# Graph convolution on one core: prologue re-ordered, loads moved into the loop, last quad of a turn taken tile by tile

## Chip, cores and metric

One core of a Trainium2 chip. The metric is the device time of one execution in microseconds. Engines: TensorE (PE, with its weight loads PEld), VectorE (DVE), ScalarE (ACT), GpSimd (POOL), and SyncE (SP), which issues plain transfers. DVEq and the like are an engine's sequencer: register loads, waits, branches.

## What is computed

One message-passing layer on 3,125 nodes of 128 features and 53,125 edges sorted by target, then a residual addition:

```python
h = jnp.maximum(_layernorm(x, axis=-1), 0.0)
y0, y1 = _fctp(x0, x1, node_attr, W_l10, W_l11)      # 128 -> 128, by blocks of 32
w = silu(lengths @ W_fc1 / sqrt(10)) @ W_fc2 / sqrt(100)   # lengths: edges x 10; w1..w4
x0s, x1s = y0[edge_src], y1[edge_src]
mid0a = w1 * x0s * ea0
mid0b = w4 * einsum('eum,em->eu', x1s, ea1) / sqrt(3)
mid1a = (w2 * x0s)[:, :, None] * ea1[:, None, :]
mid1b = w3[:, :, None] * x1s * ea0[:, None, :]
agg = segment_sum(concat([mid0a, mid0b, mid1a, mid1b]), edge_dst)
z0, z1 = _fctp(m0, m1, node_attr, W_l20, W_l21)      # m0, m1: the two parts of agg / 4
x = x + sin(pi/8) * self_connection(h) + cos(pi/8) * z
```

## The kernel before

Edges are worked in tiles of 128 and quads of four tiles: 104 quads, in 13 turns of 8 (`BODY`, step j). Everything is ordered by hand: each engine runs its own program and waits on semaphores.

**Prologue.** SP loads x in three parts, constants, indices, targets, weights, lengths (lines 290 to 310). VectorE takes each part's statistics (`statistics`, 503; three batches), variances, then the smallest and largest target of each quad (558, 559), their span (560) and two diagonal matrices of both (562), the scales of the normalisation (530), and the table (536). ScalarE centres (394) and applies ReLU (402) group by group; TensorE transposes (770) and maps by the weights (781). VectorE scales the result into `y_sb`, SP stores it as `y_table` in HBM (314). The first four quads don't read this table: GpSimd gathers rows of x itself for them (352), and they pass through the same steps as four early groups (`COL_GROUPS` 7 to 10), ended by `early_rows` (428). TensorE's product of the diagonals (802) broadcasts the quads' bases; it stands ahead of the early groups' transposes. From it VectorE works out the number of rounds (here one) and each quad's base column (575 to 589), then the targets' positions and the scaled weights (596 to 608). TensorE maps the nodes for the self-connection (816), VectorE adds that to x (640, the skip rows). Zeroing of the accumulator `agg` (128 partitions, 4 x 3,584 columns) is cut by `AGG_CUTS` over GpSimd (parts 0 and 3), VectorE (1) and ScalarE (2 and 4).

**Loop.** For the quads from the fifth on GpSimd gathers rows of `y_table`, one indirect DMA a tile, into 8 slots, four quads ahead of the slot in use (359): it needs the index copy of that quad (`idx_staged`, ScalarE, 387) and the slot's release (`y_free`, VectorE, 740). Of a turn's last quad only three tiles are gathered; the fourth is made on TensorE from one-hot matrices, which ScalarE builds out of source numbers (451), times the table (878): 31 gathers a turn. In step j TensorE runs FC2 of the next quad (834), FC1 of the one after (829), a part of the one-hot map, and then the aggregation: products times selectors, two groups of four matmuls (900, 904), after `prod_a_done` and `prod_b_done`. VectorE, in step j, loads the quad's base from SBUF into a register (714; at j=7 also two more values, 718 and 720, for what follows the loop), waits for FC2 and the gathers, multiplies by the edge weights in three operations (729, 732, 735), adds the quad before's sums to `agg` (662), releases the slot, and builds the next quad's selectors (615, four operations). At j=1 and 4 it copies 128 finished nodes out and clears them (674, 681); TensorE maps them (863, 868), VectorE adds them to the output (690), SP stores two such blocks a turn (330). ScalarE, in step j: SiLU of the next quad (439), index copy for seven quads ahead (387, also behind `y_free`), one-hot of the next part. After the loop the last sum, the last pair of blocks and its store (339) follow.

ScalarE's entry into the loop:

```python
            clear_agg(nc.scalar, 4)
            ...
            act.wait_ge(s_src, 16)
            one_hot(0, 0)
```

`one_hot` waits for `hot_read`, which TensorE raises at line 882, after its wait for all skip rows (855).

Of the kernel before, what the change touches and what calls it, by code (L numbers as in the profile page):

```python
# [37 lines left out]
P = 128  # L38
# [21 lines left out]
AGG_CUTS = (0, 24, 50, 76, 94)  # L60
LN_EPS = 1e-5
LEN_CUTS = (0, 2, 6, 10)
# [21 lines left out]
BATCHES = [(0, 4), (4, 8), (12, 13)]  # L84
# [25 lines left out]
def edge_conv_program(nc, x, consts, fc1_w, src_idx, src_rows, dst_tiles, dst_quads,  # L110
# [7 lines left out]
    with ctx:  # L118
# [74 lines left out]
        s_x = [sem(f"s_x{i}") for i in range(len(BATCHES))]  # L193
# [5 lines left out]
        s_dq = sem("s_dq")  # L199
        s_ea = sem("s_ea")  # L200
# [30 lines left out]
        gathered = [sem(f"gathered{j}") for j in range(SLOTS)]  # L231
# [58 lines left out]
        def _(sp):  # L290
            def load_x(i):
                c, n = BATCHES[i]
                sp.dma_start(x_sb[:, c:c + n, :], x_rows[:, c:c + n, :]).then_inc(s_x[i], 16)

            def load_lengths(i):
                cols = slice(LEN_CUTS[i] * QE, (LEN_CUTS + (TURNS + 1,))[i + 1] * QE)
                sp.dma_start(len_sb[:, cols], lengths[:, cols]).then_inc(s_len if i else s_len_first, 16)

            sp.sem_inc(s_out, 16)
            sp.dma_start(idx_sb[:, :], src_idx).then_inc(s_idx, 16)  # L300
# [8 lines left out]
            load_lengths(0)  # L309
# [26 lines left out]
            with nc.sync.Fori(0, PAIRS - first) as k:  # L336
                sp.wait_ge(flushed, (rounds * TURNS + k) * 2 + 4)
                c = last_pairs(first + k) * 2
                sp.dma_start(out_rows[:, bass.ds(c, 2), :],
                             out_sb[:, bass.ds(c, 2), :]).then_inc(s_out, 16)  # L340
                sp.wait_ge(s_out, stores * 16 + k * 16 + 16)
                sp.sem_inc(landed, 1)

        @block.gpsimd
        def _(pool):
# [10 lines left out]
            nc.gpsimd.memset(out_sb[:, 0:LEAD, :], 0.0).then_inc(s_blank, 1)  # L356
            clear_agg(nc.gpsimd, 3)

            def gather(j, step):
# [5 lines left out]
                for t in range(TQ if slot < SLOTS - 1 else TQ - 1):  # L365
# [3 lines left out]
                    ).then_inc(gathered[slot], 16)  # L369
# [12 lines left out]
        def _(act):  # L382
# [31 lines left out]

            for g in range(len(GROUPS)):
                centre(g)
                if g == STD_AT:
                    deviations(0, CHUNKS, 1)
# [3 lines left out]
            for g in range(len(GROUPS), len(COL_GROUPS)):  # L422
                centre(g)
# [25 lines left out]
            clear_agg(nc.scalar, 4)  # L449

            def one_hot(g, n):

                act.wait_ge(hot_read, n + 1)
                act.sem_inc(hot_begun, 1)
                lo, hi = HOT_CUTS[g], HOT_CUTS[g + 1]
                for c in range(lo, hi):
                    last = nc.scalar.activation(hot[:, g % 2, (c - lo) * P:(c - lo + 1) * P], src_sb[:, :],  # L457
                                                ACT.Abs, bias=node_neg[:, c:c + 1], scale=1.0)
                last.then_inc(hot_apart, 1)
                act.wait_ge(hot_apart, n + 1)  # L460
                both = hot[:, g % 2, 0:(hi - lo) * P]
                nc.scalar.activation(both, both, ACT.Relu, bias=1.0, scale=-1.0).then_inc(hot_made, 1)  # L462
# [6 lines left out]
            act.wait_ge(s_src, 16)  # L469
            one_hot(0, 0)  # L470
# [24 lines left out]
        def _(dve):  # L495
# [7 lines left out]
            def statistics(i):  # L503

                c, n = COL_BATCHES[i]
                if c < CHUNKS:
                    dve.wait_ge(s_x[i], 16)
# [41 lines left out]
            for i in range(nb):  # L549
                statistics(i)  # L550
            variances(0, CHUNKS)
# [454 lines left out]
```

## Time and profile before

| | us |
|---|---|
| median of three runs | 530.39 (530.2 to 530.96) |
| the profiled execution | 529.94 |
| its span in the trace | 528.1 |
| TensorE busy | 506.6 (96%) |
| GpSimd busy | 387.0 (73%) |
| VectorE busy | 364.1 (69%) |
| ScalarE busy | 261.5 (50%) |
| mean granted TensorE clock | 0.987 of full speed |

What lies around the span in the profiled execution is 1.84 us. All times of rows below are from the span's start. Matmuls are pipelined and their ends modelled, so a busy TensorE is not one at its peak. A releaser in brackets is the last event seen before the start; "issue" means that the profile shows none.

### The profile page before, as it was taken

The page shows a single profiled execution, that of the slowest core. Times are in us where ns is not written, and L with a number is a line of the kernel's source. Part 1 is how long each engine was busy: PE and PEld are TensorE (multiplying, and loading weights), DVE is VectorE, ACT ScalarE, POOL GpSimd, SP SyncE. Part 2 cuts the span into 40 slices and gives each one's busy share as a digit, 9 for nine tenths or more (in the row PEclk, how much of TensorE's full clock was granted, in tenths as well). Part 3 has the DMA queues.
Part 4 walks back from the last instruction along what each step waited for, and adds up shares of the span by engine and source line. Part 5 has one row for each costly group of instructions (what it writes and reads, how often), then busy time and mean ns, then how long its engine had stood idle before and what let it go on. Part 6 is the DMA issues. An engine that isn't in the chain of part 4 may idle for free.

```text
span 528.1 us, 12910 instructions
## 1 busy us (share of the span) xinstructions
PE 506.6 (96%) x3791; PEld 447.6 (85%) x3791; DVE 364.1 (69%) x1043; ACT 261.5 (50%) x708; POOL 387.0 (73%) x411
## 2 busy tenths in 40 slices
PE   7886999999999999999999999999999999999996
PEld 6875888888888888888899898898888887887885
DVE  6885767677777677776776767767666666666764
ACT  6875526446355265363553653644535426526522
POOL 7774777777777777777777777777777777777770
PEclk8997999999999999999999999999999999999999
DMA  9981222221221222222212222122222122222221
GB/s 255 258 344 32 56 67 55 55 65 50 60 62 52 58 61 59 60 55 55 65 50 60 61 53 69 50 59 60 55 55 65 50 60 60 54 58 61 53 56 30
DMA packets 26846, 38.82 MB, mean 74 GB/s; under 512 B 7229, under 2 KB 19389, under 8 KB 26453
## 3 DMA queue, kind: packets, MB, share of 16 engines
q0 software_dynamic: 12896, 26.44, 19.2%
q1 hardware_dynamic: 13941, 12.27, 7.3%
q8 instruction: 4, 0.07, 0.1%
q14 instruction: 5, 0.04, 0.0%
HBM read 35.21 MB, written 3.47 MB: 73 GB/s over the span
## 4 chain that ended last, share of the span: by engine, by line
PE 65%; POOL 20%; issue 8%; DVE 2%; DMA 2%; ACT 1%; DVEq 1%; POOLq 0%; ACTq 0%; SPq 0%
POOL y_src L366 18%; PE agg_ps L904 14%; PE w_ps L834 13%; PE fc_ps L829 12%; PE agg_ps L900 12%; PE win_ps L878 10%; POOL y_src L352 3%; PE flush_ps L868 2%; PE flush_ps L863 1%; DMA y_src<-x_dram,idx_sb 1%; DMA idx_sb<-src_idx_dram 1%; DMA y_src<-y_table,idx_now 0%; DVE prod L732 0%; ACT agg L285 0%; ACT y_src L433 0%
## 5 line engine op out<-in xcount | busy, mean ns | idle before, releaser
L366 POOL DMA_INDIRECT y_src<-y_table,idx_now x387 | 366.5, 947 | 123.2 <-issue 111.9
L439 ACT ACTIVATE h_sb<-fc_ps 128x512 f32<-128x512 f32 x105 | 62.7, 597 | 211.2 <-PE fc_ps L829 210.8
L615 DVE SCALAR_TENSOR_TENSOR sel<-agg_ps,dst_rel,ea_sb 128x168 f32<-128x168 f32 x416 | 134.4, 385 | 3.8
L900 PEld LDWEIGHTS agg_ps<-sel,prod 128*128 128x128 f32 x832 | 102.6, 192 | 22.5 <-issue 22.3
L834 PE MATMUL w_ps<-c_sb,h_sb 128*128 128x128 f32 x840 | 113.5, 278 | 5.1 <-ACT h_sb L439 5.1
L904 PE MATMUL agg_ps<-sel,prod 128*128 128x126 f32 x832 | 118.1, 285 | 0.0
L878 PEld LDWEIGHTS win_ps<-xn,hot 128*128 128x128 f32 x650 | 85.7, 193 | 37.8 <-issue 37.8
L457 ACT ACTIVATE hot<-src_sb,c_sb 128x128 f32<-128x128 int32 x330 | 105.0, 390 | 18.2 <-PE win_ps L878 15.8
L900 PE MATMUL agg_ps<-sel,prod 128*128 128x42 f32 x832 | 103.5, 275 | 6.4 <-DVE prod L732 6.2
L829 PE MATMUL fc_ps<-len_sb,fc_sb 128*128 (+1 forms) x212 | 109.5, 598 | 0.0
L834 PEld LDWEIGHTS w_ps<-c_sb,h_sb 128*128 128x128 f32 x840 | 103.1, 193 | 5.7 <-ACT h_sb L439 5.2
L729 DVE TENSOR_TENSOR prod<-w_ps,y_src 128x256 f32<-128x256 f32 x104 | 44.2, 425 | 91.5 <-DMA y_src<-y_table,idx_now 34.7
L904 PEld LDWEIGHTS agg_ps<-sel,prod 128*128 128x128 f32 x832 | 101.3, 192 | 0.0
L878 PE MATMUL win_ps<-xn,hot 128*128 128x128 f32 x650 | 85.8, 276 | 0.0
L662 DVE TENSOR_TENSOR agg<-agg,agg_ps 128x168 f32 x105 | 34.0, 324 | 50.3 <-PE agg_ps L904 50.3
L735 DVE TENSOR_TENSOR prod<-w_ps,y_src 128x384 f32<-128x384 f32 x104 | 57.0, 548 | 0.0
L732 DVE TENSOR_TENSOR prod<-w_ps,y_src 128x384 f32<-128x384 f32 x104 | 57.0, 548 | 0.0
L462 ACT ACTIVATE hot<-hot 128x512 f32<-128x512 f32 (+1 forms) x79 | 51.3, 649 | 2.5
L829 PEld LDWEIGHTS fc_ps<-len_sb,fc_sb 128*128 128x128 f32 x212 | 32.4, 193 | 0.0
L387 ACT COPY idx_now<-idx_sb 128x4 int32 (+1 forms) x107 | 19.8, 187 | 13.2 <-DVEq L740 12.8
L868 PE MATMUL flush_ps<-c_sb,stage_sb 128*128 128x64 f32 x162 | 21.1, 266 | 0.0
L868 PEld LDWEIGHTS flush_ps<-c_sb,stage_sb 128*128 128x128 f32 x162 | 20.3, 192 | 0.0
(97 smaller groups left out, 211.8 us busy)
## 6 DMA issues: line engine op xcount, KB each, us to landing
y_src<-y_table,idx_now POOLq DMA_INDIRECT x387
len_sb<-lengths_dram SPq DMA_DIRECT2D x3, 1024.0 KB
out_dram<-out_sb SPq DMA_DIRECT2D x14, 128.0 KB, 1.9
y_table<-xn SPq DMA_DIRECT2D x6, 256.0 KB, 3.3
src_sb<-src_rows_dram SPq DMA_DIRECT2D x14, 64.0 KB
ea_sb<-edge_at_dram SPq DMA_DIRECT2D x1, 840.0 KB, 6.8
out_sb<-x_dram SPq DMA_DIRECT2D x1, 832.0 KB, 7.7
out_sb<-x_dram SPq DMA_DIRECT2D x1, 512.0 KB, 4.6
```

The costliest lines, as they stand in the source:

```text
L366: pool.indirect_dma_start(y_src[:, slot, t, 0:FEAT], None, y_table[:, :], bass.IndirectOffsetOnAxis(idx_now[:, slot, t:t + 1], 0),).then_i ...
L439: nc.scalar.activation(h_sb[:, i, :], fc1_ps[i][:, :], ACT.Silu, scale=C_FC1).then_inc(silu_done, 1)
L457: last = nc.scalar.activation(hot[:, g % 2, (c - lo) * P:(c - lo + 1) * P], src_sb[:, :], ACT.Abs, bias=node_neg[:, c:c + 1], scale=1.0)
L615: last = nc.vector.scalar_tensor_tensor(sel[:, i, t, :, :], places.unsqueeze(1).to_broadcast([P, NK, WIN]), dst_rel[:, bass.ds(col + t, 1) ...
L732: nc.vector.tensor_tensor(pr[:, :, 0, 1:4, :], w[:, :, 2:3, :].to_broadcast([P, TQ, 3, MUL]), y[:, :, 1:4, :], ALU.mult).then_inc(prod_a_d ...
L735: nc.vector.tensor_tensor(pr[:, :, 1, 1:4, :], w[:, :, 3:4, :].to_broadcast([P, TQ, 3, MUL]), y[:, :, 1:4, :], ALU.mult).then_inc(prod_b_d ...
L829: nc.tensor.matmul(fc1_ps[i][:, :], fc1_sb[:, group, :], len_sb[:, col], start=True, stop=True).then_inc(fc1_done, 1)
L834: last = nc.tensor.matmul(w_ps[i][:, t * P:(t + 1) * P], h_sb[:, i, t * P:(t + 1) * P], fc2_sb[:, :], start=True, stop=True)
L868: last = nc.tensor.matmul(cols, stage_sb[:, 1 + d, half, :], wd, start=False, stop=(d == 2))
L878: last = nc.tensor.matmul(rows_ps, hot[:, g % 2, (c - lo) * P:(c - lo + 1) * P], y_sb[:, c, :], start=(c == 0), stop=(c == CHUNKS - 1))
L900: nc.tensor.matmul(agg_ps[i][:, 0:WIN], prod[:, i, t, 0, :], sel[:, i, t, 0, :], start=(t == 0), stop=(t == TQ - 1))
L904: last = nc.tensor.matmul(agg_ps[i][:, WIN:NK * WIN], prod[:, i, t, 1, :], sel[:, i, t, 1:NK, :].rearrange("p k n -> p (k n)"), start=(t = ...
```

## The change

- **SP** loads the lengths of turn 0 at the start, those of turn b+1 within turn b; of the edge attributes only the last four columns at the start (`s_ea_first`), the rest once the table is stored. The last pair of output blocks is stored as two halves.
- **GpSimd** no longer zeroes the LEAD rows and part 3 of `agg`; its part 0 grows from 24 to 27 units of 128 columns.
- **VectorE** takes these two and a new part 4 (12 and 8 units) between statistics, which come in five batches. The span and the diagonals move behind the table; the third and fourth early groups' statistics stand around the scaling of targets and weights.
- **ScalarE** clears part 5 (13 units) after the first centring; the root moves one group later; the first one-hot moves from the loop's entry to ahead of the last early group's centring.
- **TensorE** raises `hot_read` and `rows_mapped` at its start and no longer waits for all lengths ahead of the loop; at j=6 it waits for the next turn's lengths.
- In the loop the two values for the end are loaded at j=0, and the base of quad j=7 at j=5. At j=7 VectorE multiplies tile by tile (12 operations for 3), the one-hot's tile first, each when its gather has landed (`tile_gathered`), with the sum of the quad before after the second tile; TensorE aggregates tile by tile (the same 8 matmuls).

```diff
-AGG_CUTS = (0, 24, 50, 76, 94)
+AGG_CUTS = (0, 27, 53, 79, 91, 99)
-STD_AT = 3
+STD_AT = 4
+LAST_ORDER = (TQ - 1,) + tuple(range(TQ - 1))
-BATCHES = [(0, 4), (4, 8), (12, 13)]
+LOADS = [(0, 4), (4, 8), (12, 13)]
+BATCHES = [(0, 4), (4, 4), (8, 4), (12, 4), (16, 9)]
...
-            load_lengths(0)
+            load_lengths(0, s_len_first)
+            sp.dma_start(ea_sb[:, TILES:, :], edge_at[:, TILES:, :]).then_inc(s_ea_first, 16)
...
-            sp.dma_start(ea_sb[:, :, :], edge_at).then_inc(s_ea, 16)
-            for i in range(1, len(LEN_CUTS)):
-                load_lengths(i)
+            sp.wait_ge(s_table, 16 * len(GROUPS))
+            sp.dma_start(ea_sb[:, 0:TILES, :], edge_at[:, 0:TILES, :]).then_inc(s_ea, 16)
...
+                    sp.wait_ge(s_len, turn * 16 + 16)
+                    load_lengths(b + 1, s_len)
                     sp.wait_ge(hot_apart, turn * HOTS + HOTS)
...
-                sp.wait_ge(flushed, (rounds * TURNS + k) * 2 + 4)
-                sp.dma_start(out_rows[:, bass.ds(c, 2), :],
-                             out_sb[:, bass.ds(c, 2), :]).then_inc(s_out, 16)
+                for half in range(2):
+                    sp.wait_ge(flushed, (rounds * TURNS + k) * 2 + 3 + half)
+                    sp.dma_start(out_rows[:, bass.ds(c + half, 1), :],
+                                 out_sb[:, bass.ds(c + half, 1), :]).then_inc(s_out, 16)
...
-            nc.gpsimd.memset(out_sb[:, 0:LEAD, :], 0.0).then_inc(s_blank, 1)
-            clear_agg(nc.gpsimd, 3)
...
             for g in range(len(GROUPS)):
                 centre(g)
+                if g == 0:
+                    clear_agg(nc.scalar, 5)
...
             for g in range(len(GROUPS), len(COL_GROUPS)):
+                if g == len(COL_GROUPS) - 1:
+                    act.wait_ge(s_src, 16)
+                    one_hot(0, 0)
                 centre(g)
...
-            clear_agg(nc.scalar, 4)
...
-            act.wait_ge(s_src, 16)
-            one_hot(0, 0)
...
                 statistics(i)
+                if i == 0:
+                    nc.vector.memset(out_sb[:, 0:LEAD, :], 0.0).then_inc(s_blank, 1)
+                    clear_agg(nc.vector, 3)
+                if i == 2:
+                    clear_agg(nc.vector, 4)
...
             for g in range(3, ng):
                 table(g)
+            link(nc.vector.tensor_tensor(q_span[:, :], q_max[:, :], q_min[:, :], ALU.subtract))
+            for a, ends in enumerate((q_min, q_span)):
+                last = nc.vector.tensor_scalar(diag[:, a, :], ident[0:QUADS, 0:QUADS], ends[:, 0:1], None,
+                                               ALU.mult)
+            last.then_inc(s_diag, 1)
             statistics(nb + 1)
...
-            for q in range(2, EARLY):
-                statistics(nb + q)
-            variances(CHUNKS, EARLY * TQ)
+            statistics(nb + 2)
...
             last.then_inc(s_wscaled, 1)
+
+            statistics(nb + 3)
+            variances(CHUNKS, EARLY * TQ)
...
-                        if j == BODY - 1:
+                        if j < BODY - 1:
+                            base = nc.vector.value_load(base_row[0:1, bass.ds(quad, 1)],
...
+                        else:
+                            base = next_base
+                        if j == BODY - 3:
+                            next_base = nc.vector.value_load(base_row[0:1, bass.ds(quad + 2, 1)],
...
+                        if j == 0:
                             last_base = nc.vector.value_load(base_row[0:1, QUADS:QUADS + 1],
...
+                            dve.wait_ge(fc2_done, step + 1)
+                            for n, t in enumerate(LAST_ORDER):
+                                if n == 0:
+                                    dve.wait_ge(rows_mapped, turn + 2)
+                                else:
+                                    dve.wait_ge(tile_gathered[t], turn * 16 + 16)
...
+                                if n < TQ - 1:
+                                    second_half.then_inc(tile_done, 1)
+                                if n == 1:
+                                    add_sums(base, 1 - i, step)
+                            first_half.then_inc(prod_a_done, 1)
+                            second_half.then_inc(prod_b_done, 1)
...
+            pe.sem_inc(hot_read, 2)
+            pe.sem_inc(rows_mapped, 1)
             pe.wait_ge(s_ones, 1)
...
-            pe.sem_inc(hot_read, 2)
-            pe.sem_inc(rows_mapped, 1)
-            pe.wait_ge(s_len, 16 * (len(LEN_CUTS) - 1))
...
+                            for n, t in enumerate(LAST_ORDER):
+                                if n < TQ - 1:
+                                    pe.wait_ge(tile_done, turn * (TQ - 1) + n + 1)
+                                else:
+                                    pe.wait_ge(prod_b_done, step + 1)
...
```

## Rows read from the trace of the kernel before

**Rows 1.** Windows, one turn: start:end length, busy us (instructions) by engine, clock, DMA, GB/s

```profile
334.03:369.70 35.67, 35.67 (x275) 31.85 (x274) 25.33 (x71) 17.34 (x48) 26.84 (x30) 1.00 0.22 57
```

**Rows 2.** Timeline of GpSimd, 26 to 56 us: start, length, engine, line, operation, [idle before]

```profile
26.44 0.95 POOL L366 DMA_INDIRECT y_src<-y_table,idx_now  x1 [0.39 <-issue]
...
50.19 0.94 POOL L366 DMA_INDIRECT y_src<-y_table,idx_now  x1 [1.02 <-ACT idx_now L387]
...
55.48 0.94 POOL L366 DMA_INDIRECT y_src<-y_table,idx_now  x1 [0.61 <-issue]
```

**Rows 3.** Timeline of the other engines at the loop's entry, 40 to 50 us

```profile
40.98 0.27 DVE L640 SCALAR_TENSOR_TENSOR out_sb<-flush_ps,y_scale,out_sb 128x128 f32<-128x128 f32 x1
41.47 1.57 ACT L457 ACTIVATE hot<-src_sb,c_sb 128x128 f32<-128x128 int32 x5 [1.48 <-issue]
43.07 0.74 ACT L462 ACTIVATE hot<-hot 128x640 f32<-128x640 f32 x1
44.08 0.42 DVE L729 TENSOR_TENSOR prod<-w_ps,y_src 128x256 f32<-128x256 f32 x1 [1.26 <-issue]
44.89 0.55 DVE L735 TENSOR_TENSOR prod<-w_ps,y_src 128x384 f32<-128x384 f32 x1
44.89 2.07 PE L834 MATMUL w_ps<-c_sb,h_sb 128*128 128x128 f32 x8 [5.06 <-ACT h_sb L439]
49.20 0.18 ACT L387 COPY idx_now<-idx_sb 128x4 int32 x1
```

**Rows 4.** Timeline of the prologue, 8 to 32 us

```profile
8.83 1.28 ACT L399 ACTIVATE xn<-out_sb,m_neg 128x128 f32<-128x128 f32 x4 [2.04 <-DVE m_neg L513]
15.82 0.37 DVE L562 TENSOR_SCALAR diag<-c_sb,q_span 104x104 f32<-104x104 f32 x1
20.80 0.52 PE L802 MATMUL win_ps<-diag,ones 104*128 104x208 f32 x2
21.39 0.28 DVE L540 TENSOR_TENSOR xn<-agg_ps,y_scale 128x128 f32<-128x128 f32 x1
21.79 0.60 ACT L406 ACTIVATE y_src<-fc_ps 128x512 f32<-128x512 f32 x1 [0.47 <-PE fc_ps L777]
26.67 0.60 ACT L406 ACTIVATE y_src<-fc_ps 128x512 f32<-128x512 f32 x1 [0.42 <-PE fc_ps L777]
27.18 0.87 DVE L511 BATCH_NORM_STATS2 stats<-y_src 128x6 f32<-128x128 f32 x4 [2.24 <-DMA y_src<-x_dram,idx_sb]
28.29 1.28 ACT L399 ACTIVATE y_src<-y_src,m_neg 128x128 f32<-128x128 f32 x4 [1.02 <-DVE m_neg L513]
31.27 0.25 DVE L532 RECIPROCAL rstd<-std 128x16 f32<-128x16 f32 x1
```

**Rows 5.** Chain of waits in order of time, 516 to 519 us: start, length, what

```profile
516.85 0.31 DVEq L718
...
518.06 0.02 DVEq L720
```

**Rows 6.** Timeline of the end, 508 to 526 us

```profile
508.74 0.42 DVE L729 TENSOR_TENSOR prod<-w_ps,y_src 128x256 f32<-128x256 f32 x1 [0.90 <-DMA y_src<-y_table,idx_now]
...
513.59 0.42 DVE L729 TENSOR_TENSOR prod<-w_ps,y_src 128x256 f32<-128x256 f32 x1 [1.92 <-PE w_ps L834]
...
514.81 0.94 POOL L366 DMA_INDIRECT y_src<-y_table,idx_now  x1 [0.30 <-issue]
...
516.48 1.06 PE L834 MATMUL w_ps<-c_sb,h_sb 128*128 128x128 f32 x8
...
520.06 1.29 DVE L615 SCALAR_TENSOR_TENSOR sel<-agg_ps,dst_rel,ea_sb 128x168 f32<-128x168 f32 x4
...
521.61 0.33 DVE L662 TENSOR_TENSOR agg<-agg,agg_ps 128x168 f32 x1 [0.25 <-PE agg_ps L904]
...
525.63 0.40 SPq L339 DMA_DIRECT2D out_dram<-out_sb  x1
```

**Rows 7.** Windows, 10 to 15 us, with the columns of rows 1

```profile
10.00:15.00 5.00, 5.00 (x23) 4.59 (x23) 4.40 (x22) 3.88 (x13) 3.77 (x4) 0.50 1.04 334
```

More of the change, by code:

```diff
@@ L81 @@
 C_FC1 = 1.0 / math.sqrt(BASIS)
-BATCHES = [(0, 4), (4, 8), (12, 13)]
+LOADS = [(0, 4), (4, 8), (12, 13)]
+BATCHES = [(0, 4), (4, 4), (8, 4), (12, 4), (16, 9)]
+LOAD_OF = [next(i for i, (c, m) in enumerate(LOADS) if c <= b < c + m) for b, _ in BATCHES]
 GROUPS = [(c, min(4, CHUNKS - c)) for c in range(0, CHUNKS, 4)]
@@ L190, in edge_conv_program @@
         self_ps = [flush_ps, win_ps, agg_ps[1]]
-        s_x = [sem(f"s_x{i}") for i in range(len(BATCHES))]
+        s_x = [sem(f"s_x{i}") for i in range(len(LOADS))]
         s_first = sem("s_first")
@@ L199, in edge_conv_program @@
         s_dq = sem("s_dq")
+        s_ea_first = sem("s_ea_first")
         s_ea = sem("s_ea")
@@ L230, in edge_conv_program @@
         quads_begun = sem("quads_begun")
-        gathered = [sem(f"gathered{j}") for j in range(SLOTS)]
+        gathered = [sem(f"gathered{j}") for j in range(SLOTS - 1)]
+        tile_gathered = [sem(f"tile_gathered{t}") for t in range(TQ - 1)]
+        tile_done = sem("tile_done")
         fc1_done = sem("fc1_done")
@@ L413, in deviations, with one_hot @@
                 nc.scalar.activation(std[:, c:c + n], var[:, c:c + n], ACT.Sqrt).then_inc(s_std, 1)
+            def one_hot(g, n):
+                act.wait_ge(hot_read, n + 1)
+                act.sem_inc(hot_begun, 1)
+                lo, hi = HOT_CUTS[g], HOT_CUTS[g + 1]
+                for c in range(lo, hi):
+                    last = nc.scalar.activation(hot[:, g % 2, (c - lo) * P:(c - lo + 1) * P], src_sb[:, :],
+                                                ACT.Abs, bias=node_neg[:, c:c + 1], scale=1.0)
+                last.then_inc(hot_apart, 1)
+                act.wait_ge(hot_apart, n + 1)
+                both = hot[:, g % 2, 0:(hi - lo) * P]
+                nc.scalar.activation(both, both, ACT.Relu, bias=1.0, scale=-1.0).then_inc(hot_made, 1)
             for g in range(len(GROUPS)):
                 centre(g)
+                if g == 0:
+                    clear_agg(nc.scalar, 5)
                 if g == STD_AT:
@@ L448, in _ @@
                     silu(0)
-            clear_agg(nc.scalar, 4)
[L451 to L462, printed above, removed]
             def mapped_rows(turn):
@@ L559, in _ @@
             link(nc.vector.tensor_reduce(q_max[:, :], dq_sb[:, :], AX.X, ALU.max))
-            link(nc.vector.tensor_tensor(q_span[:, :], q_max[:, :], q_min[:, :], ALU.subtract))
-            for a, ends in enumerate((q_min, q_span)):
-                last = nc.vector.tensor_scalar(diag[:, a, :], ident[0:QUADS, 0:QUADS], ends[:, 0:1], None,
-                                               ALU.mult)
-            last.then_inc(s_diag, 1)
             scales(0, CHUNKS, attr_sb, 1)
```

103 lines of the change are left out of this document (62 added, 41 removed).

## The prediction

> **What bounds the kernel now.** I read the busy time by turn first, then GpSimd's queue in order of time, then the instructions at the loop's entry, last the end of the run.
>
> In the turn from 334 to 370 us TensorE is busy for all of its 35.67 us [rows 1], so it looks like the bound. GpSimd's queue says otherwise: it starts a gather every 1.25 us, from 55.48 us to the last start at 514.81 us [rows 2, 6]. That is 387 - 12 - 3 - 4 = 368 gathers, hence (514.81 - 55.48)/367 = 1.252 us each, and the 31 of a turn make 38.8 us, more than TensorE's 35.67. TensorE starts with gathers in hand and uses them up; from then on it waits. **GpSimd is the bound** from the moment its queue no longer pauses. Time is won or lost in two places: the time from which the queue runs without a pause, and what follows its last gather.
>
> The queue starts at 26.44 us and gets 12 gathers off; three more follow; the quad at 50.19 us, the first into slot 0 again, waits for an index copy on ScalarE that ended at 49.38 (49.20 + 0.18) [rows 2, 3], so 0.81 us lie between copy and gather. The next quad is late once more (55.48, where 50.19 + 4 x 1.25 makes 55.19). Without that the unbroken line would start at 55.48 - 5.0 = 50.48 us. I count from this.
>
> That copy (turn step j=1) needs the SiLU of its step, hence TensorE's first loop step, and the release of slot 0, when VectorE ends its first product. TensorE's loop began at 44.89 us [rows 3], because the second SiLU stood on ScalarE behind the first one-hot (41.47 to 43.81 us), and this behind a semaphore that TensorE raised only after VectorE's last skip row (ended 41.25 us). VectorE's first product ran from 44.08 to 45.44 us [rows 3].
>
> **The change, part by part.**
>
> *ScalarE and TensorE at the loop's entry.* The one-hot and the last clear go ahead, the semaphore is raised at TensorE's start. So TensorE's loop starts when the last skip row is done, at 41.25 + about 0.6 us, not at 44.89. From its start to the copy at j=1 there were 4.31 us (44.89 to 49.20), its matmuls at half pace; even so the copy could start at 46.2 us. It is then set by **slot 0**, VectorE's first product.
>
> *VectorE's first product.* Three things make it up. (a) Two register loads move from j=7 to j=0: from 516.85 to 518.08 us they took 1.23 us [rows 5], in line on VectorE's sequencer, and at the loop's entry nothing covers them: +1.25 us with dispatch. (b) The preparation before it, worked out below: +0.5 us. (c) The 2.83 us from the last skip row (41.25) to 44.08 stay. So the product starts at 44.08 + 0.5 + 1.25 = 45.83, ends 1.36 us later at 47.2; the copy, 0.18 us long and some 0.2 behind it, ends near 47.55, and the gather starts 0.81 us on: 48.35 us, against 50.48. **Term 1: -2.1 us.** GpSimd itself could do it sooner: even from 26.44 us, 15 gathers end at 45.2. So the two memsets taken from it gain nothing, and its larger first clear costs nothing: both lie in 3 us of waiting for slot 0.
>
> *The preparation, +0.5 us.* VectorE ends the table at 21.67 us [rows 4]. The span and the diagonal, now behind it, took 0.75 us (three operations, the last ended 16.19); two further statistics batches cost a little, so I put the table's end at 21.2 and the diagonal's at 21.95. TensorE's product of it, at 20.80 before, stands ahead of the early groups' transposes; it comes near 22.1, and the first early group's ReLU, 0.99 us behind it (21.79), at 23.1. Some 0.3 us comes back where ScalarE waited for means: the third such ReLU goes from 26.67 to 27.6 and ends at 28.1. Then the one-hot, 2.34 us (41.47 to 43.81 before [rows 3]), and only then the centring of the last group, 28.29 before, now 30.4. With its 1.28 us and the root, the deviations end near 31.8. Against that: the 2.24 us that VectorE waited for the last early gather [rows 4] now hold the target and weight scaling. The final scales began at 31.27, behind this scaling; now at 31.85, behind ScalarE: +0.55 us, and the early groups' last map, the early rows and the skip rows follow by as much. Bounds: were the one-hot covered wholly, the scales could begin at 29.7 (-1.6); if the diagonal's delay adds up in full, +1.5. I take +0.5, which all its parts from rows give.
>
> *Clears and batches early on.* The clear on ScalarE (1664 columns) lies in its 2.04 us wait for the second means [rows 4], those on VectorE in its waits for the second and third part of x: nothing. Without that cover they would come on top of the preparation, within its +1.5.
>
> *Loads.* The lengths are due a turn ahead of their use at j=6, by SP's queue, which waits most of a turn anyway. The edge attributes are asked for once the table has landed (by 26.44, where the gathers start) and needed at the loop's entry, 15 us later: nothing. SP's new waits hold back only its own source and output transfers.
>
> *The end.* Here all counts from the gathers. Quad 5's product starts at 508.74 us as its gather lands [rows 6], and its base's load just fitted in after a clear. The added load at j=5 (half of 1.23) stands in that line: +0.6 us for this product, and TensorE's aggregation follows it at once. Quad 6's product at 513.59 waits for TensorE, so the 0.6 us go on to the last quad's FC2 (516.48, ended 517.54), now 518.15. From there to the last sum VectorE took 4.07 us (521.61). The new order has 12 products: from 0.42 us for 256 columns and 0.55 for 384 follow 0.23 and 0.26 for 64 and 96, less the 0.08 by which neighbours overlap (0.42 + 0.55 + 0.55 make 1.52, the three took 1.36): 0.51 us a tile, 2.3 for four with their waits. With the sum in between (0.3), the selectors (1.29) and dispatch that is 4.0 us. The last gather (start 514.81) has landed before the last FC2 ends, so splitting by tile finds nothing to wait for; what TensorE wins by starting on early tiles, VectorE's queue takes back. **Term 2: +0.55 us**; bounds -0.4 (j=5's load hidden) and +1.5.
>
> In the Trainium skill, "VectorE: DVE Perf Modes", section "The TRN2 errata", speaks against this split: each small operation pays a fixed latency again, and it advises tiles of 512 elements up. By its figure of (N+151)/0.96 ns each, one after the other, the twelve would take an estimated 2.95 us, and the sum would be 0.9 us worse. For one operation the rows agree (0.42 us for 256 columns); that neighbours don't overlap they deny, 1.36 us for three whose lengths add to 1.52.
>
> *Output.* The last store is issued at 525.63 us [rows 6] and the span ends 2.47 us later; half its bytes now leave earlier. Between 0 and -0.3: **term 3: -0.1 us.**
>
> Sum: -2.1 + 0.55 - 0.1 = -1.65 us. The profiled execution took 529.94 us, 0.45 below the median of 530.39; from the median the forecast is 528.7 us (-0.31%).
>
> **Rivals.**
>
> *B, the preparation shortens.* If the one-hot is covered (ScalarE waits 1.02 us at 28.29 [rows 4]) and the earlier weight scaling tells, the first product comes 1.6 to 2.1 us sooner than I say: 530.39 - 1.65 - 2.0 = 526.7 us. For: VectorE's 2.24 us wait goes. Against: the diagonal stands before the transposes. GpSimd's 45.2 us would end it at 525.6.
>
> *C, small products don't overlap.* Four tiles at 0.75 us in place of 0.51 make the end 0.95 us longer: -0.7, 529.7 us. For: a dozen short operations in line. Against: three large ones took 0.16 us less than their lengths add to [rows 3]. A preparation 1 us longer ends at the same time.
>
> *D, slower: the lengths' loads slow the gathers.* They now come in every turn, on the engines that carry the gathers, and GpSimd is the bound: 0.3 us lost a turn, over 12 turns, cost 3.6 us: 532.3 us. From (1.65 + 1.06)/12 = 0.23 us a turn it decides for slower. Against: from 10 to 15 us, at a DMA share of 1.04, four gathers fit into 5 us as ever [rows 7].
>
> **How the numbers follow.** Forecast A 0.53 (527.6 to 529.6), B 0.18, C 0.20, D 0.09. A difference under 0.2% (1.06 us: 529.33 to 531.45) can't be told from no change. A gives faster 0.48 and same 0.05, B faster, C same but for 0.02, D slower: faster 0.68, same 0.23, slower 0.09. The range from 526.3 to 530.3 takes in A, C and the greater part of B.
>
> **What would show it.** In the new profile: the first gather into slot 0 near 48.3 us, behind an index copy that VectorE released; TensorE's loop from about 42 us; the first product near 45.8 us with two register loads more in front; the pitch of 1.252 us unchanged; 4.1 us from the last FC2's end to the last sum. It is wrong if slot 0 is refilled before 47 us (B), if the last quad's products take over 2.8 us (C), or if the pitch rises (D).

## The result, and the profile of the changed kernel

The changed kernel takes 530.0 us in the median of 22 runs, the kernel before 530.82 in as many; the ratio of the comparison, which is not the quotient of these two medians (0.9985), is 0.997, interval 0.9959 to 0.9982, or an estimated -1.6 us. The forecast from 530.39 was -1.65 us (-0.31%). By the ratio the sum came out near that, but by luck: in the profiled execution both large terms have the other sign (+1.6 for -2.1 and -1.0 for +0.55) and cancel to almost nothing, and over the runs the first term fell about as far short of its forecast as the other two went beyond theirs (estimated further down).

The profiled execution took 530.34 us, its span is 528.2 us. GpSimd's queue in order of time (beside [rows 2, 6]):

```profile
27.15 0.94 POOL L373 DMA_INDIRECT y_src<-y_table,idx_now  x1 [3.41 <-DMA y_table<-xn]
...
43.58 0.94 POOL L373 DMA_INDIRECT y_src<-y_table,idx_now  x1 [1.69 <-ACT idx_now L394]
...
52.09 0.94 POOL L373 DMA_INDIRECT y_src<-y_table,idx_now  x1 [5.08 <-ACT idx_now L394]
...
516.26 0.94 POOL L373 DMA_INDIRECT y_src<-y_table,idx_now  x1 [0.30 <-issue]
```

The gather into slot 0 starts at 52.09 us: 48.35 was forecast, and before the unbroken line began at 50.48. From there (516.26 - 52.09)/371 = 1.251 us a gather, as ever: the lengths' loads slow nothing. The last gather starts 1.45 us later than before, but only 11.94 us of the span follow it, where 13.29 followed before (528.1 - 514.81). So 1.45 us were lost in front and 1.35 won at the end; the span is 0.1 us longer in this execution.

The loss in front, instruction by instruction (timelines of the engines; beside [rows 3, 4]):

```profile
22.29 0.62 PE L849 MATMUL win_ps<-diag,ones 104*128 104x208 f32 x2 [2.25 <-DVE diag L582]
24.03 2.07 PE L835 MATMUL agg_ps<-c_sb,y_src 128*128 128x128 f32 x8 [0.69 <-ACT y_src L413]
27.65 2.07 PE L835 MATMUL w_ps<-c_sb,y_src 128*128 128x128 f32 x8 [0.69 <-ACT y_src L413]
34.74 0.26 DVE L541 RECIPROCAL rstd<-std 128x16 f32<-128x16 f32 x1 [5.44 <-ACT std L420]
45.22 0.27 DVE L655 SCALAR_TENSOR_TENSOR out_sb<-flush_ps,y_scale,out_sb 128x128 f32<-128x128 f32 x1
46.03 1.15 PE L881 MATMUL w_ps<-c_sb,h_sb 128*128 128x128 f32 x8 [1.96 <-DVE out_sb L655]
49.55 0.42 DVE L749 TENSOR_TENSOR prod<-w_ps,y_src 128x256 f32<-128x256 f32 x1 [2.49 <-issue]
51.09 0.19 ACT L394 COPY idx_now<-idx_sb 128x4 int32 x1 [1.81 <-DVEq L760]
```

From the bottom: the copy waits for VectorE's release, as forecast. The first product waits 2.49 us on its own sequencer, 1.23 more than before [rows 3]: the two register loads. TensorE's loop starts right behind the last skip row, as forecast. But that row starts at 45.22 us where it started at 40.98, and the final scales (the reciprocal) at 34.74 where they started at 31.27. On top stands why: TensorE has nothing to do for 2.25 us before the product of the diagonals, and its eight maps then take 2.07 us.

The chain of waits shows one thing more, ahead of the first FC1:

```profile
36.83 0.59 issue
37.42 1.10 PE fc_ps L876 x2
```

Before, FC1 followed the last map of the early groups without a gap: the two register loads that TensorE's program has ahead of it do not show there.

Windows of the same stretch, columns as in [rows 1]; the clock is the last figure but two:

```profile
20.00:24.00 4.00, 1.09 (x7) 0.78 (x6) 3.90 (x18) 1.60 (x6) 2.83 (x4) 0.93 1.02 292
24.00:28.00 4.00, 3.28 (x13) 2.88 (x14) 3.77 (x18) 2.15 (x7) 0.85 (x1) 0.50 0.62 155
28.00:32.00 4.00, 4.00 (x20) 4.00 (x20) 1.19 (x8) 2.15 (x8) 2.93 (x4) 0.50 0.81 295
```

Before, the granted clock was 1.00 in all of them; here it is 0.50, the level of 1.2 GHz, from 24 to 32 us, after the 2.25 us in which TensorE had no work. The Trainium skill, "TensorE: Matmul & The Clock Gate", section "Part 1: The HAM clock gate", says that the engine's clock follows how busy it has been of late, and that an idle one runs at half rate; the fall behind the idle 2.25 us agrees with that here, but e2 below, idle for 2.19 us at the same place, kept 1.00.

The end (timelines of VectorE, TensorE and SP; beside [rows 6]):

```profile
515.11 0.42 DVE L749 TENSOR_TENSOR prod<-w_ps,y_src 128x256 f32<-128x256 f32 x1 [1.26 <-DMA y_src<-y_table,idx_now]
...
518.19 0.21 DVE L772 TENSOR_TENSOR prod<-w_ps,y_src 128x64 f32<-128x64 f32 x1
518.24 1.06 PE L881 MATMUL w_ps<-c_sb,h_sb 128*128 128x128 f32 x8
518.32 0.25 DVE L774 TENSOR_TENSOR prod<-w_ps,y_src 128x96 f32<-128x96 f32 x1
518.48 0.25 DVE L776 TENSOR_TENSOR prod<-w_ps,y_src 128x96 f32<-128x96 f32 x1
518.65 0.21 DVE L772 TENSOR_TENSOR prod<-w_ps,y_src 128x64 f32<-128x64 f32 x1
...
520.10 0.25 DVE L776 TENSOR_TENSOR prod<-w_ps,y_src 128x96 f32<-128x96 f32 x1
520.65 1.29 DVE L630 SCALAR_TENSOR_TENSOR sel<-agg_ps,dst_rel,ea_sb 128x168 f32<-128x168 f32 x4 [0.30 <-DVE prod L776]
522.08 0.33 DVE L678 TENSOR_TENSOR agg<-agg,agg_ps 128x168 f32 x1
525.32 1.07 SPq L348 DMA_DIRECT2D out_dram<-out_sb  x2
```

The twelve products start 0.13 to 0.17 us apart and, with the sum between them, take 2.16 us (518.19 to 520.35). The last one ends 4.09 us after the last gather's start; before it was 4.95 (519.76 - 514.81).

### The profile page after: what moved, and what is told of

Its sections match the earlier page's. It is cut to its first block, busy times and chain, and to the rows that moved or that the text cites. A ratio compares the mean times of both kernels' runs of the same rounds, so it can differ in the third digit from the quotient of the medians.

```text
span 528.2 us, 13114 instructions
## 1 busy us (share of the span) xinstructions
PE 509.2 (96%) x3791; PEld 451.0 (85%) x3791; DVE 373.0 (71%) x1165; ACT 261.0 (49%) x708; POOL 384.7 (73%) x409
## 3 DMA queue, kind: packets, MB, share of 16 engines
q0 software_dynamic: 12896, 26.44, 19.6%
q1 hardware_dynamic: 15541, 12.27, 8.0%
## 4 chain that ended last, share of the span: by engine, by line
PE 68%; POOL 14%; issue 6%; DVE 5%; DMA 3%; DVEq 1%; POOLq 0%; ACT 0%; SPq 0%; ACTq 0%
POOL y_src L373 14%; PE w_ps L881 13%; PE fc_ps L876 13%; PE agg_ps L951 12%; PE agg_ps L947 11%; PE win_ps L925 10%; PE flush_ps L915 3%; PE agg_ps L964 2%; DMA out_sb<-x_dram 2%; DMA y_src<-y_table,idx_now 1%; PE agg_ps L962 1%; PE flush_ps L910 1%; DVE xn L549 1%; DVE prod L752 1%; PE w_ps L835 1%
## 5 line engine op out<-in xcount | busy, mean ns | idle before, releaser
L749 DVE TENSOR_TENSOR prod<-w_ps,y_src 128x256 f32<-128x256 f32 x91 | 38.6, 425 | 91.7 <-DMA y_src<-y_table,idx_now 46.3
L951 PE MATMUL agg_ps<-sel,prod 128*128 128x126 f32 x728 | 103.4, 285 | 0.0
L947 PEld LDWEIGHTS agg_ps<-sel,prod 128*128 128x128 f32 x728 | 89.5, 192 | 15.3 <-issue 13.1
L947 PE MATMUL agg_ps<-sel,prod 128*128 128x42 f32 x728 | 91.0, 275 | 6.2 <-DVE prod L752 5.6
L951 PEld LDWEIGHTS agg_ps<-sel,prod 128*128 128x128 f32 x728 | 88.6, 192 | 0.0
L755 DVE TENSOR_TENSOR prod<-w_ps,y_src 128x384 f32<-128x384 f32 x91 | 49.9, 548 | 0.0
L752 DVE TENSOR_TENSOR prod<-w_ps,y_src 128x384 f32<-128x384 f32 x91 | 49.8, 548 | 0.0
L964 PE MATMUL agg_ps<-sel,prod 128*128 128x126 f32 x104 | 23.5, 314 | 0.0
L962 PEld LDWEIGHTS agg_ps<-sel,prod 128*128 128x128 f32 x104 | 16.8, 192 | 6.2 <-issue 3.6
```

Of the source, the lines that this page charges most:

```text
L752: nc.vector.tensor_tensor(pr[:, :, 0, 1:4, :], w[:, :, 2:3, :].to_broadcast([P, TQ, 3, MUL]), y[:, :, 1:4, :], ALU.mult).then_inc(prod_a_d ...
L755: nc.vector.tensor_tensor(pr[:, :, 1, 1:4, :], w[:, :, 3:4, :].to_broadcast([P, TQ, 3, MUL]), y[:, :, 1:4, :], ALU.mult).then_inc(prod_b_d ...
L947: nc.tensor.matmul(agg_ps[i][:, 0:WIN], prod[:, i, t, 0, :], sel[:, i, t, 0, :], start=(t == 0), stop=(t == TQ - 1))
L951: last = nc.tensor.matmul(agg_ps[i][:, WIN:NK * WIN], prod[:, i, t, 1, :], sel[:, i, t, 1:NK, :].rearrange("p k n -> p (k n)"), start=(t = ...
```

## The experiments

Eleven kernels ran, in three groups (e1 to e4, e7 to e10, e11 to e13) that each share runs of the kernel before (medians 531.0, 530.72 and 530.83 us); ratios can be compared across groups. Each edit is against the changed kernel unless said otherwise. "Slot 0" is the start of the first gather into it, "tail" the time from the last gather's start to the span's end, "clock" the mean granted clock from 24 to 28 and from 32 to 36 us of the profiled execution. Tails of kernels with the same end (e1, e3, e7 to e12) lie between 11.65 and 11.98 us.

| run | median us | ratio to before, interval | profiled us | last skip row | slot 0 | tail | clock |
|---|---|---|---|---|---|---|---|
| before (result) | 530.82 | | 529.94 | 40.98 | 50.19 | 13.29 | 1.00, 1.00 |
| changed (result) | 530.0 | 0.997, 0.9959 to 0.9982 | 530.34 | 45.22 | 52.09 | 11.94 | 0.50, 0.79 |
| e1 diagonals back | 528.14 | 0.9938, 0.9910 to 0.9965 | 526.91 | 42.06 | 48.95 | 11.73 | 1.00, 0.67 |
| e2 loads behind | 529.12 | 0.9954, 0.9931 to 0.9977 | 527.92 | 42.91 | 48.65 | 12.52 | 1.00, 0.59 |
| e3 one-hot back | 526.67 | 0.9898, 0.9861 to 0.9936 | 528.45 | 43.01 | 50.12 | 11.71 | 0.51, 1.00 |
| e4 whole last quad | 529.71 | 0.9967, 0.9942 to 0.9992 | 528.98 | 42.78 | 49.89 | 11.95 | 1.00, 0.57 |
| e7 e1 + e3 + loads of j=0 behind | 526.48 | 0.9896, 0.9867 to 0.9925 | 526.68 | 40.62 | 47.60 | 11.96 | 1.00, 1.00 |
| e8 e1 + e3 | 526.02 | 0.9902, 0.9878 to 0.9925 | 526.23 | 39.84 | 46.81 | 11.98 | 1.00, 1.00 |
| e9 18 products in the gap | 529.67 | 0.9965, 0.9947 to 0.9983 | 528.93 | 43.70 | 50.57 | 11.74 | 1.00, 1.00 |
| e10 unaltered | 529.22 | 0.9963, 0.9946 to 0.9980 | 528.44 | 43.07 | 50.17 | 11.93 | 1.00, 0.58 |
| e11 8 products in the gap | 527.60 | 0.9936, 0.9913 to 0.9958 | 527.60 | 42.56 | 49.61 | 11.65 | 1.00, 1.00 |
| e12 unaltered | 528.96 | 0.9952, 0.9927 to 0.9977 | 530.30 | 44.83 | 51.71 | 11.77 | 0.52, 1.00 |
| e13 before, loads moved | 529.77 | 0.9976, 0.9953 to 0.9999 | 531.58 | 43.26 | 52.46 | 12.27 | 1.00, 0.60 |

**e1, span and diagonals ahead of the table's scales again.**

```diff
+            link(nc.vector.tensor_tensor(q_span[:, :], q_max[:, :], q_min[:, :], ALU.subtract))
...
             scales(0, CHUNKS, attr_sb, 1)
...
-            link(nc.vector.tensor_tensor(q_span[:, :], q_max[:, :], q_min[:, :], ALU.subtract))
...
```

> The changed kernel with the span and the two diagonals put back ahead of the table, all else as changed. My theory now: moved behind the table they leave TensorE idle for 2.25 us (20.04 to 22.29 us in the profile after), its granted clock then falls to half until about 33 us, and the early groups run late by 3 us. It expects: no such gap, clock full from 24 to 33 us, the last skip row near 42 us (45.5 now), the first gather into slot 0 near 49 us (52.1 now), 3.0 us less than the changed kernel (527.0). Rival U: the one-hot on ScalarE ahead of the last centring is what costs, the clock is a side matter: then under 1 us, 529.2 or more. Rival V: the table's late landing holds GpSimd: no difference, 530.0.

528.14 us, between the theory and its rival. The first early ReLU comes at 21.44 us (23.38 in the changed kernel), the clock is 1.00 to 28 us. The one-hot still stands ahead of the last centring, and TensorE waits there once more, 1.44 us; from 32 to 36 us its mean clock is 0.67, where the theory had a full clock until 33 us.

**e2, the loads behind work.** The two for the end go behind j=0's product and sum, the last quad's base behind j=6's.

```diff
-                        if j == BODY - 3:
-                            next_base = nc.vector.value_load(base_row[0:1, bass.ds(quad + 2, 1)],
...
                             dve.sem_inc(y_free, 1)
+                            if j == 0:
+                                last_base = ...
+                                first = ...
+                            if j == BODY - 2:
+                                next_base = ...
```

> The changed kernel with the register loads placed elsewhere: the two for the end behind the product and sum of j=0 (not in front), the base of the last quad behind the product and sum of j=6 (not in front at j=5). My theory: in front they are bare, 1.24 us at the loop's entry and 0.7 us at quad 5 in the last turn. It expects the first product 1.2 us sooner after the last skip row (2.8 us, not 4.1), the end from the last gather's start 11.3 us long (11.9 now), together 1.9 us less than the changed kernel: 528.1. Rival: TensorE sets the end whatever VectorE does and slot 0 is set by ScalarE's SiLU: no difference, 530.0.

In front as expected: the first product waits 1.27 us instead of 2.49. But the median lies 1.0 us above the expected 528.1, and its interval overlaps those of the unaltered kernel (e10, e12). The end got longer, against the expectation (VectorE's timeline):

```profile
513.37 0.32 DVE L678 TENSOR_TENSOR agg<-agg,agg_ps 128x168 f32 x1
514.54 1.29 DVE L630 SCALAR_TENSOR_TENSOR sel<-agg_ps,dst_rel,ea_sb 128x168 f32<-128x168 f32 x4 [0.85 <-issue]
516.01 0.21 DVE L771 TENSOR_TENSOR prod<-w_ps,y_src 128x64 f32<-128x64 f32 x1
```

The load behind j=6's sum holds the last selectors for 0.85 us, and the first tile's product starts 2.83 us after the last gather's start (513.18), not 1.93 as in the changed kernel. At j=5 the same load costs the end nothing: the quad after it waits for its gather again ([1.26 <-DMA] at 515.11 above).

**e3, the first one-hot back at ScalarE's entry into the loop.**

```diff
-                if g == len(COL_GROUPS) - 1:
-                    act.wait_ge(s_src, 16)
-                    one_hot(0, 0)
...
+            act.wait_ge(s_src, 16)
+            one_hot(0, 0)
             act.wait_ge(s_rounds, 1)
```

> The changed kernel with the first one-hot put back to ScalarE's loop entry (the semaphore still raised at TensorE's start). My theory: ahead of the last early group's centring it costs its full 2.2 us there, since ScalarE has nothing to wait for at that point. It expects the last centring and the last skip row 2.2 us sooner, ScalarE's second SiLU still ahead of the first product, slot 0 refilled 2.2 us sooner: 527.8 us. Rival: at the loop's entry it delays the SiLU and with it the copy for slot 0 by as much as it gives: 530.0 or more.

526.67 us, better than expected, although the profiled execution, the slowest of the six, has the fallen clock (0.51 from 24 to 28 us). Against e12's profile, whose clock fell alike, the last skip row starts 1.82 us sooner. By ratio the move is worth at least as much as e1's (0.9898 against 0.9938, the intervals overlap), so the runs do not rule out e1's rival, that the one-hot's place is what costs most. At the entry the one-hot now runs at 39.29 us, ahead of the last skip rows, since the semaphore is raised at TensorE's start: it had to be freed, not moved.

**e4, the last quad in three products and two groups of matmuls, as before; the loads as changed.**

```diff
-                            for n, t in enumerate(LAST_ORDER):
...
+                            for t in range(TQ - 1):
+                                dve.wait_ge(tile_gathered[t], turn * 16 + 16)
+                            w = w_ps[i][:, :].rearrange("p (t k u) -> p t k u", t=TQ, k=4)
...
```

> The changed kernel with the last quad of a turn multiplied whole again in three operations and aggregated in two groups of four; the register loads stay where the change put them. My theory: in the profile after TensorE works without a pause from quad 5's aggregation (511.95 us) to the last one (521.95), so the split by tile gains nothing at the end; what shortened the end is that no register load stands in front of the last product. It expects the end within 0.3 us of the changed kernel, 530.0. Rival: the split is what shortened the end: 1.0 us longer, 531.0.

The tail is 11.95 us against 11.94: the split by tile gains nothing.

```profile
517.57 0.42 DVE L770 TENSOR_TENSOR prod<-w_ps,y_src 128x256 f32<-128x256 f32 x1 [0.67 <-DMA y_src<-y_table,idx_now]
517.91 0.55 DVE L773 TENSOR_TENSOR prod<-w_ps,y_src 128x384 f32<-128x384 f32 x1
518.38 0.55 DVE L776 TENSOR_TENSOR prod<-w_ps,y_src 128x384 f32<-128x384 f32 x1
```

The large products wait for the gather (they start 2.62 us after its start at 514.95) and end 3.98 us after that start; the twelve small ones start at 1.93 and end at 4.09. What they win by starting 0.7 us sooner they lose by taking 0.8 us longer.

**e7 and e8, the moves together.** e8 is e1 with e3; e7 also puts the two loads for the end behind j=0's product and sum, with the base's load left at j=5.

> The changed kernel with three moves: span and diagonals back ahead of the table's scales, the first one-hot back at ScalarE's entry into the loop, the two loads for the end behind the product and sum of j=0 (the base's load stays at j=5, unlike in the run before where the move to j=6 lengthened the end). Theory (the three costs lie one behind the other on the way to slot 0): last skip row near 40.5 us, two register loads fewer in front of the first product (wait near 1.3 us), which starts near 43.5; first gather into slot 0 near 46.0, where GpSimd's own 15 gathers from 27.15 us end too (45.9); last gather's start to the span's end 11.9 us again. Time: slot 0 plus 478.2 us, as in the changed kernel's profiled run (530.34 - 52.09) = 524.2 us. Rival (the costs lie side by side, ScalarE's centring or the last wait for TensorE hides one behind the other): no better than the best of the three alone, 526.5 us, slot 0 not before 48.0. If the tail is 12.5 us or more, the two loads at j=0, not the one at j=6, had lengthened the end in the run before.

> The changed kernel with two moves: span and diagonals back ahead of the table's scales, and the first one-hot back at ScalarE's entry into the loop; the loads for the end stay at j=0. Theory: with TensorE not left without work before the early groups and ScalarE's centring not held by the one-hot, the clock stays near 1.00 from 20 to 36 us, the last skip row starts near 40.5 us, the first product near 44.7 (2.5 us of waiting with its register loads), slot 0 near 47.2, the time 525.4 us: 1.2 us above the run with the loads moved as well. Rival (the half clock comes anyway, as in the run with the one-hot alone moved back): last skip row near 42 us, slot 0 near 49, 527.0 us.

In e8 the clock stays at 1.00 from 20 to 36 us, the last skip row starts at 39.84 us and slot 0 is refilled at 46.81, both a little sooner than the theory had it; the median of 526.02 us is 0.6 above the expected one, but 3.2 below the unaltered kernel of the same group, and the intervals do not touch. It is the fastest version by median, and faster than both kernels. That it is faster than e3 is not shown: the ratios are 0.9902 and 0.9898, so once the one-hot is freed, these runs tell no gain from the diagonals' place. In the profiles e7 starts its first product 0.5 us sooner still (43.73 against 44.26), and its median is no lower. GpSimd's queue in e7's profile tells why:

```profile
28.73 0.97 POOL L373 DMA_INDIRECT y_src<-y_table,idx_now  x1 [4.94 <-DMA y_table<-xn]
30.00 0.95 POOL L373 DMA_INDIRECT y_src<-y_table,idx_now  x1 [0.30 <-issue]
...
47.60 0.95 POOL L373 DMA_INDIRECT y_src<-y_table,idx_now  x1 [0.30 <-issue]
...
512.74 0.94 POOL L373 DMA_INDIRECT y_src<-y_table,idx_now  x1 [0.31 <-issue]
```

It no longer pauses: (512.74 - 28.73)/386 = 1.254 us from the first gather to the last. The bound is now the moment at which the table has landed, 28.73 us in this execution, 27.62 in e8's, by 26.44 before. e7's expectation counted from 27.15; its median missed by 2.3 us, and 1.58 us of such a miss lie here in the profiled execution. Why the table lands later was not tried.

**e9 and e11, work for TensorE in the gap; e10 and e12 the kernel unaltered.** The products' results are never read.

```diff
             maps(len(GROUPS) - 1)
+            for _ in range(18):
+                nc.tensor.matmul(win_ps[:, 0:P], ones[:, :], ones[:, :], start=True, stop=True)
             pe.wait_ge(s_diag, 1)
```

> The changed kernel with its order untouched, and 18 products of ones by ones (results never read) on TensorE between its last map of the table and its wait for the diagonal, so that it does not stand idle for 2.25 us there. Theory (the idle gap lets the clock fall, and the half clock makes the early groups late): granted clock 1.00 from 22 to 28 us, eight maps in 1.1 to 1.2 us in place of 2.07, early ReLUs at the pace of the kernel before, last skip row near 42.8 us in place of 45.2, slot 0 near 49.7, median 1.5 to 2.4 us below that of the unaltered changed kernel on the same chip. Rival (the fall of the clock only accompanies the late order, whose waits on ScalarE set the end anyway): median within 0.5 us of the unaltered one.

> The changed kernel unaltered, on the same chip as the other three. Both theories: near 530 us, ratio to the kernel before 0.996 to 0.998; slot 0 near 52 us where the clock is at half from 24 to 32 us, and near 49.7 us where it isn't. If it is below 529 us here, the differences of the other three are to be read against that.

e9's median is 0.45 us above e10's, where the theory had it 1.5 to 2.4 below. It tells nothing of the clock by its time: the filling itself was too long (TensorE's timeline).

```profile
19.50 4.18 PE L846 MATMUL win_ps<-ones 128*128 128x128 f32 x36
23.52 0.52 PE L850 MATMUL win_ps<-diag,ones 104*128 104x208 f32 x2
```

The 18 products are 36 instructions; the product of the diagonals stood behind them until 23.52 us, though its operands were done at 21.52 (21.25 + 0.27). So e11 has 8:

> The run with 18 filling products missed its purpose: each took two passes, 4.18 us in all, so the product of the diagonal stood 2 us longer in TensorE's queue. Here 8 of them, 1.86 us by the same row, which end at about the time the diagonal does. Theory (the fall of the clock after the idle gap makes the early groups late and is worth about 2 us wherever it falls): granted clock 1.00 from 20 to 30 us in the profiled run, eight maps in about 1.16 us, last skip row near 42.8, and a median 0.8 to 2 us below the unaltered changed kernel of the same call, as the clock falls in most of its executions. Rival (the clock only accompanies the order; ScalarE's centring behind the one-hot sets the end either way): medians within 0.5 us.

> The changed kernel unaltered, as the yardstick of this call: 529.0 to 530.2 us, ratio near 0.997.

```profile
19.83 1.95 PE L846 MATMUL win_ps<-ones 128*128 128x128 f32 x16
22.29 0.62 PE L850 MATMUL win_ps<-diag,ones 104*128 104x208 f32 x2 [0.51 <-DVE diag L582]
...
24.03 1.16 PE L835 MATMUL agg_ps<-c_sb,y_src 128*128 128x128 f32 x8 [0.69 <-ACT y_src L413]
```

Windows of e11, with the columns of [rows 1]:

```profile
24.00:28.00 4.00, 3.29 (x27) 3.05 (x28) 3.77 (x18) 2.96 (x10) 0.75 (x1) 1.00 0.58 163
28.00:32.00 4.00, 2.55 (x20) 1.99 (x19) 1.17 (x8) 3.97 (x12) 3.08 (x4) 1.00 0.79 284
```

The diagonals come at the same 22.29 us as in the changed kernel's profile, and the first early maps at the same 24.03; but they take 1.16 us, not 2.07, the clock is 1.00 in all windows from 20 to 36 us, and the last skip row starts at 42.56 instead of 45.22: **2.66 us for the clock alone**, between two executions with the same order. Over runs it is less, since the clock does not fall in each execution of the unaltered kernel: in e10's it stayed at 1.00 until 32 us, and fell only then (0.58 from 32 to 36 us). The medians differ by 1.36 us, as the theory had it, but their intervals overlap, so this size is uncertain. The 46 executions of the unaltered kernel in the result, e10 and e12 point the same way: the 15 with a mean clock of 0.990 or more have a median of 528.12 us, the 31 with 0.987 or less 530.05; where in the span the clock fell is on record for the three profiled ones alone.

**e13, the kernel before with the loads moved and nothing else.**

```diff
-                        base = nc.vector.value_load(base_row[0:1, bass.ds(quad, 1)],
+                        if j < BODY - 1:
+                            base = nc.vector.value_load(base_row[0:1, bass.ds(quad, 1)],
...
-                        if j == BODY - 1:
+                        if j == 0:
...
```

> The kernel BEFORE with one part of the change alone: the two register loads for the end at j=0, the last quad's base loaded at j=5, nothing of it left at j=7. Theory (the loads at j=7 stood in front of the last product, and the one at j=5 is free): last gather's start to the span's end 11.9 to 12.1 us in place of 13.29; the loads at j=0 delay the first product to about 45.3 us, but the copy for slot 0 waits there for TensorE's late start and stays near 49.2, so that the whole comes to 1.2 us below the kernel before, 529.5 us. Rival (the end became shorter through the tile-wise products): tail unchanged near 13.3 us, time 530.7 or, if the loads at j=0 show, up to 532.

```profile
517.23 0.95 POOL L366 DMA_INDIRECT y_src<-y_table,idx_now  x1 [0.30 <-issue]
...
519.83 0.42 DVE L735 TENSOR_TENSOR prod<-w_ps,y_src 128x256 f32<-128x256 f32 x1 [0.69 <-DMA y_src<-y_table,idx_now]
```

The last quad's product now waits for its gather, 2.60 us after the gather's start; before it came 3.60 us after (518.41 - 514.81). The tail falls from 13.29 to 12.27 us, 1.02 of the 1.35 won; 11.9 to 12.1 was expected. The rest is the output: from the end of the last output row to the span's end it is 2.72 us here (526.78 to 529.5), 2.75 before, 2.37 in the changed kernel (525.83 to 528.2) and 2.38 in e4 (524.52 to 526.9), which stores in halves too. In front the expectation failed: the first product starts at 47.59 us (45.3 expected) and slot 0 is refilled at 52.46 (50.19 before), in an execution with a clock of 0.60 from 32 to 36 us, whose 531.58 us lie 1.8 above the median. The kernel before, too, can thus lose the clock earlier than in its profile. The median of 529.77 agrees with the 529.5 expected, but its interval reaches almost to no change.

## Why the prediction was right in sum and wrong in its terms

**Term 1 (-2.1 us) was +1.6 in the profiled execution** (52.09 against 50.48). Which engine sets slot 0, the copy behind VectorE's release, TensorE's start behind the last skip row, and the register loads (+1.23 for 1.25) were as written. The step that failed is "the preparation, +0.5 us": it was +4.24 (45.22 against 40.98), beyond the prediction's own bound of +1.5. It has three parts:

- The final scales: +0.55 forecast. With the clock at 1.00 until then they came at 31.81 us in e10, where the prediction had 31.85; the third early ReLU came at 27.68 (27.6 forecast) and the last centring at 30.41 (30.4). By the order of the work this part was right. In e11, which has the filling, they came at 32.07 us: +0.8. The one-hot's 2.34 us are in this part, as the prediction had them.
- From the scales to the last skip row 9.71 us before (31.27 to 40.98), 10.48 after (34.74 to 45.22): +0.77, unseen. It is 10.48 or 10.49 in e7, e8, e9, e11 and e12 as well, and 11.26 in e10, whose clock fell in this stretch. TensorE stands 0.59 us ahead of the first FC1 in the chain. The prediction let the skip rows "follow by as much" and did not ask what TensorE's wait for scaled weights (1.34 us at 31.29 before) had covered; that the register loads are the whole of it was not tried.
- The clock, +2.66, unseen. The prediction moved the product of the diagonals to 22.1 us and wrote down the delay, but not that TensorE would have nothing to do before it. [rows 4] show an engine without such a gap, and the price of half a clock stood in [rows 3], where eight FC2 matmuls take 2.07 us.

0.8 + 0.77 + 2.66 = 4.23, by the clocks of the result's profile and of e11. Where the clock held at first, term 1 still fell short: in e10 (0.58 from 32 to 36 us) the quad after slot 0's is late (55.59), so that the line begins at 55.59 - 5.0 = 50.6 us, by the count that gave 50.48; in e11 (1.00 until 40 us) it begins at 49.61, -0.9. Over the runs, the ratio's -1.6 us less the -1.35 of the end leaves an estimated -0.2 for term 1: 1.9 short of its forecast, while terms 2 and 3 together came out 1.8 better than theirs. That is the luck in the sum.

**Term 2 (+0.55) was -1.0.** The misread step is "quad 6's product at 513.59 waits for TensorE". In step j FC2 runs for the next quad: in the changed profile VectorE's last products start at 518.19, before the FC2 of that step (518.24) has begun. Two rows of the profile before, TensorE's and VectorE's, show what the prediction read otherwise:

```profile
512.47 1.11 PE L834 MATMUL w_ps<-c_sb,h_sb 128*128 128x128 f32 x8
...
518.41 0.42 DVE L729 TENSOR_TENSOR prod<-w_ps,y_src 128x256 f32<-128x256 f32 x1 [1.62 <-PE w_ps L834]
```

The FC2 that ended at 513.58, just ahead of quad 6's product, was quad 7's: the bracket names the last event seen, not what the program waited for. By the program's order that product's wait was the gather's, started three pitches before the last, at 511.06 us, 2.53 us ahead of it; in the changed profile the same product waits 2.59 us from its gather's start (512.52 to 515.11). The last quad's FC2, then, was done at 513.58 and not at 517.54, and the last product, at 518.41, stood behind the register loads that ended at 518.08 [rows 5], as e13 shows; that they went away from there was counted as a cost at j=0 and not as a gain at j=7. The load at j=5 was priced at 0.6 us and is free for the end, as e2 shows from the other side.

**The split by tile**, within term 2, was judged right: it brings nothing (e4). Its price was 0.46 us a tile from start to start (518.19 to 518.65), 0.51 forecast. The Trainium skill's figure ("VectorE: DVE Perf Modes", section "The TRN2 errata") agrees with the length of one row: 64 and 96 columns make an estimated 0.224 and 0.257 us, the rows say 0.21 and 0.25. That the operations follow one another without overlap, rival C, the starts deny.

**Term 3 (-0.1)** measured -0.38 (2.75 to 2.37); its bound was -0.3.

**Rivals.** D is out by the pitch (1.251 us). B did not happen in the changed kernel, but a shorter preparation can be had: with the one-hot freed and the diagonals in front (e8), the skip row starts 1.14 us earlier than before and the kernel is 1% faster than before. GpSimd's own limit, which the prediction put at 45.2 us, is what e7 runs into, later because the table lands later.

## What to carry to other kernels

When an operation is moved behind another, write down not only when its consumer starts but what the consumer's engine does until then. An idle stretch on TensorE in a prologue can cost more by the slower matmuls after it than by its own length (here 2.66 against 2.25 us). An operation that waits only for a semaphore raised too late need not be moved: with the semaphore raised early, the first one-hot ran in time at its old place (e3). And when a load leaves a place, price both places: at j=7 the same 1.23 us of register loads stood in front of the last product of all, while at j=5 the quad after it waits for data anyway.

## What the runs showed that was not expected

- Half the clock for 8 us and more after 2.25 us without work cost 2.66 us. It falls there in one execution and not in another of the same kernel: from 24 to 28 us it was 0.50 in the result's profile, 0.52 in e12's and 1.00 in e10's. Each profile has a stretch of lowered clock somewhere between 20 and 52 us (before: 0.50 from 44 to 48; e11: 0.59 from 44 to 48; e8: 0.68 from 48 to 52); what differs is the work that it meets. What decides where it falls stays open.
- Products of 64 and 96 columns, 0.21 and 0.25 us long, start 0.13 to 0.17 us apart on VectorE.
- Two stores of 64 KB for one of 128 KB bring the end 0.38 us forward.
- The first gather waits for the table until 27.04 to 28.73 us in executions of the changed order, where it started at 26.44 before, though VectorE finished it at 21.67 in the profiles before and after. The table's stores land in 3.8 us in the median after, 3.3 before, and the last is issued at 22.4 us, 21.9 before; why is open.
